# One softmax step for two tiles of queries over two PSUM banks, in a decoder layer on eight cores

### Which function is being tuned?

```
scores = einsum('bhqd,bhkd->bhqk', qs, ks) * SCALE
attn   = softmax(scores, axis=-1)
out    = einsum('bhqk,bhkd->bhqd', attn, v)
return out.reshape(b, t, H * VD) @ wo
```

### What does the change do?

The two banks become one tensor X of [128, 2, 512]. DVE takes one maximum over the last axis of both tiles (result [128, 2]), one reciprocal of [128, 2], and one multiplication of both tiles by the reciprocal, broadcast along the keys (a tensor_tensor where there were two tensor_scalar). The scores and the exponentials stay one for each tile. Waits count heads instead of tiles.

```diff
             def scores(n, t):
                 if n:
-                    pe.wait_ge(s["probs_done"], QT * (n - 1) + t + 1)
+                    pe.wait_ge(s["probs_done"], n)
...
             def turn(n, t):
-                pe.wait_ge(s["probs_done"], QT * n + t + 1)
+                pe.wait_ge(s["probs_done"], n + 1)
...
             def softmax(n, t):
-                act.wait_ge(s["max_done"], QT * n + t + 1)
+                act.wait_ge(s["max_done"], n + 1)
...
-            def row_max(n, t):
-                dve.wait_ge(s["scores_done"], QT * n + t + 1)
-                dve.tensor_reduce(neg_max[:, n % 2, t:t + 1], S[t][:, :], AX.X, ALU.max, negate=True)\
+            def row_max(n):
+                dve.wait_ge(s["scores_done"], QT * (n + 1))
+                dve.tensor_reduce(neg_max[:, n % 2, :], kept["both"][:, :, :], AX.X, ALU.max, negate=True)\
                    .then_inc(s["max_done"], 1)
 
-            def normalise(n, t):
-                dve.wait_ge(s["exp_done"], QT * n + t + 1)
-                dve.reciprocal(inv[:, n % 2, t:t + 1], total[:, n % 2, t:t + 1]).then_inc(s["inv_done"], 1)
-                dve.wait_ge(s["inv_done"], QT * n + t + 1)
+            def normalise(n):
+                dve.wait_ge(s["exp_done"], QT * (n + 1))
+                dve.reciprocal(inv[:, n % 2, :], total[:, n % 2, :]).then_inc(s["inv_done"], 1)
+                dve.wait_ge(s["inv_done"], n + 1)
                 if n:
-                    dve.wait_ge(s["turned"], QT * (n - 1) + t + 1)
-                dve.tensor_scalar(probs[:, t, :], S[t][:, :], inv[:, n % 2, t:t + 1], None, ALU.mult)\
+                    dve.wait_ge(s["turned"], QT * n)
+                dve.tensor_tensor(probs[:, :, :], kept["both"][:, :, :],
+                                  inv[:, n % 2, :].unsqueeze(2).to_broadcast([P, QT, T]), ALU.mult)\
                    .then_inc(s["probs_done"], 1)
...
             def period(n):
                 split_turned(n, 0)
-                if n + 1 < H:
-                    row_max(n + 1, 0)
                 split_turned(n, 1)
                 if n + 1 < H:
-                    row_max(n + 1, 1)
+                    row_max(n + 1)
...
-                if n + 1 < H:
-                    normalise(n + 1, 0)
                 if n:
                     split_values(n - 1)
...
                 if n + 1 < H:
-                    normalise(n + 1, 1)
+                    normalise(n + 1)
...
-        kept["X"] = m.banks("X", QT)
+        both = ctx.enter_context(nc.psum_tensor("X", [P, QT, 512], F32))
+        kept["both"], kept["X"] = both, [both[:, t, :] for t in range(QT)]
```

More of the change, by code:

```diff
@@ L950, in _ @@
             split_k(0)
[L951 to L954, removed]
+            row_max(0)
+            normalise(0)
             dve.wait_ge(s["rows_kept"], 1)
```

### Where does the old version spend its time?

The page is one execution under the profiler, slowest core; times in us unless marked ns, Lnnn a source line. Parts: engine busy times, 40 slices in busy tenths (PEclk is TensorE's granted clock), DMA queues, the critical chain, the costliest instruction groups (busy, mean ns, idle before and its releaser), DMA issues. The chain is left out here.

```text
span 293.5 us, 4346 instructions; the slowest of 8 cores (286.5 to 293.5 us)
## 1 busy us (share of the span) xinstructions
PE 263.0 (90%) x1477; PEld 213.4 (73%) x1477; DVE 207.9 (71%) x404; ACT 166.4 (57%) x339; POOL 141.4 (48%) x101
## 2 busy tenths in 40 slices
PE   5396878999999999999987999999889998999992
PEld 5395456787678777887775776646779978999992
DVE  0468898957677898989984443745645999984634
ACT  2157788865748686868776624324637464432332
POOL 1223248765291848775926565222322566643320
PEclk9999799999999999999999999659999999888887
DMA  5991115407236111121004066200013656552001
GB/s 96 277 302 45 46 26 187 146 16 210 73 107 189 41 70 38 73 56 52 2 1 143 2 142 186 112 2 0 0 43 129 211 200 218 160 146 71 2 0 71
DMA packets 15154, 28.55 MB, mean 97 GB/s; under 512 B 2614, under 2 KB 5366, under 8 KB 15132
## 3 DMA queue, kind: packets, MB, share of 16 engines
q1 hardware_dynamic: 15132, 28.27, 32.0%
HBM read 26.82 MB, written 0.52 MB: 93 GB/s over the span
## 5 line engine op out<-in xcount | busy, mean ns | idle before, releaser
L1631 PE MATMUL GU<-xT_hi,gu_hi 128*128 128x256 f32 x112 | 29.6, 294 | 2.1 <-issue 1.6
L1007 POOL TENSOR_TENSOR wvo_lo<-wvo_raw,wvo_hi 128x1280 fp32r<-128x1280 f32 x8 | 23.5, 2942 | 14.6 <-ACT wvo_hi L632 14.6
L643 ACT ACTIVATE X<-X,neg_max 128x512 f32<-128x512 f32 x32 | 21.1, 660 | 15.2 <-DVE neg_max L847 14.5
L1631 PE MATMUL GU<-xT_hi,gu_lo 128*128 128x256 f32 x112 | 29.4, 292 | 0.0
L1512 POOL TENSOR_TENSOR gu_lo<-gu_raw,gu_hi 128x1536 fp32r<-128x1536 f32 (+1 forms) x8 | 25.3, 3168 | 8.1 <-ACT gu_hi L1502 5.7
L861 DVE TENSOR_TENSOR pT_lo<-TR,pT_hi 128x512 fp32r<-128x512 f32 x32 | 21.8, 682 | 6.0 <-ACT pT_hi L650 5.8
L1631 PEld LDWEIGHTS GU<-xT_hi,gu_hi 128*128 128x128 f32 x112 | 22.8, 204 | 3.2 <-issue 2.0
L856 DVE TENSOR_SCALAR probs<-X,inv 128x512 f32<-128x512 f32 x32 | 24.0, 751 | 1.1
L233 POOL TENSOR_TENSOR q_lo<-q_rot,q_hi 128x512 fp32r<-128x512 f32 x8 | 10.2, 1277 | 27.5 <-ACT q_hi L614 27.5
L1895 POOL TENSOR_TENSOR fh_lo<-h,fh_hi 128x256 fp32r<-128x256 f32 x12 | 9.3, 772 | 29.4 <-DVE fh_hi L1779 29.4
L1631 PEld LDWEIGHTS GU<-xT_hi,gu_lo 128*128 128x128 f32 x112 | 22.9, 204 | 0.2
(11 more groups left out here) (370 smaller groups left out, 820.1 us busy)
## 6 DMA issues: line engine op xcount, KB each, us to landing
gu_raw<-in_wgu_dram SPq DMA_DIRECT2D x6, 1024.0 KB, 7.5
wvo_raw<-in_wvo_dram SPq DMA_DIRECT2D x8, 640.0 KB, 4.1
dn_raw<-in_wdn_dram SPq DMA_DIRECT2D x6, 512.0 KB, 5.3
wqk_raw<-in_wqk_dram SPq DMA_DIRECT2D x8, 320.0 KB, 6.9
stage<-in_xwkv_dram SPq DMA_DIRECT2D x2, 1024.0 KB, 6.6
stage<-in_x_dram SPq DMA_DIRECT2D x2, 512.0 KB, 10.1
stage<-in_xwq_dram SPq DMA_DIRECT2D x1, 1024.0 KB, 6.9
stage<-in_xwo_dram SPq DMA_DIRECT2D x1, 1024.0 KB, 5.0
```

The costliest lines, as they stand in the source:

```text
L643: act.activation(S[t][:, :], S[t][:, :], ACT.Exp, bias=neg_max[:, n % 2, t:t + 1], scale=1.0, accum_out=total[:, n % 2, t:t + 1]).then_inc ...
L1007: pool.tensor_tensor(wvo_lo[:, j % 2, :], wvo_raw[:, j % 2, :], f32(wvo_hi[:, j % 2, :]), ALU.subtract)\
L1631: mm = pe.matmul(GU[k % 2 * HT + a][:, u * NQ:(u + 1) * NQ], lhsT, rhs, start=i == 0, stop=i == len(steps) - 1)
```

### What were the times without the change?

| | |
|---|---|
| median of 3 runs | 293.7 us (292.78 to 294.73) |
| the profiled execution's own span | 293.5 us, slowest core (286.5 to 293.5 over the cores) |
| busy: PE, DVE, ACT, POOL | 90%, 71%, 57%, 48% of the span |
| stretch 60 to 110 us: PE, DVE, ACT busy | 49.09, 37.90, 32.62 us of 50; granted clock 1.00 |
| stretch 110 to 160 us: PE, DVE, ACT busy | 45.62, 43.08, 36.48 us of 50; granted clock 1.00 |

### What was predicted before the run?

PE's stream bounded the loop before; after, a serial softmax loop of 8.35 us a head against 7.57 sets the end. 11.7 us over 15 heads plus 4 us of odd jobs gives 293.7 + 15.7 = 309.4 us, range 301 to 320.

### What happened to the run time?

New time over old: 1.073, so slower.

| | before | after |
|---|---|---|
| median, runs taken in turn on one chip | 294.98 us | 315.62 us |
| ratio of the times | | 1.073, 95% interval 1.066 to 1.079 |
| the profiled execution's own time, span of its slowest core | span 293.5 us | time 314.34 us, span 312.6 us |
| the loop, median of 8 cores | 112.4 us | 134.2 us |

The loop is the time from the first transposes of head 0 to the first transposes of head 15 in the profiled execution, read on each core from the starts of the transposes; it is the best measure of the change, since the rest of the kernel is the same.

The account below looks back on a forecast made before the run.

Parts of the forecast that it names:

- TensorE is full before, so the softmax just fits: Loop before the change: PE fills nearly all of a 7.57 us head period, and the head's softmax just fits.
- The new loop is 8.35 us: Head loop after, first transposes to first transposes: copy, exponentials, normalisation, remainder and joint operations, all serial, 8.35 us together.
- The loop is 0.78 us longer than before, 11.7 us over 15 heads: Per head, the new serial loop exceeds the old 7.57 us period by 0.78 us; 11.7 us over 15 heads.
- The odd jobs cost, with all, 4 us: End of some heads: DVE and ACT jobs (context keys, weight splits) now precede the remainders starting the loop; 4 us for all.
- The other side: Softmax loop: cheap joint operations fit it below 7.57 us, saved DVE time shortens heads where DVE was behind; 291 us, faster 0.04.

### Why the time rose by 7% and the prediction held in direction and range

The forecast was a loss of 15.7 us and 309.4 us in all; the loss was 20.6 us, 315.62 us in all.

**The main cause.** The change made the softmax of a head one serial loop over both tiles: remainders and joint maximum on DVE, both exponentials on ACT, joint normalisation on DVE, then TensorE. Before, the tiles were half a head apart, and DVE worked on one while ACT worked on the other. TensorE, which had filled the loop, now waits 20.3 us for the probabilities, and the loop over 15 heads grew from 112.4 to 134.2 us. With the two tiles' steps put together, but a maximum and a multiplication still for each tile and only the reciprocal joint, the loop already took 122.7 us (kernel 1.029 of before); joining them, with a lower clock in some heads, gave the rest. The joint maximum alone cost 8.5 us of loop, the joint normalisation alone 10.0. What the joining saved, 2.4 us of maxima and 4.4 us of multiplications over the kernel, was off the limiting path.

**TensorE is full before, so the softmax just fits.** Right on the average: the prediction took a head for 7.57 us throughout. But the heads are uneven, as core 0 shows (us from first transposes to first transposes; after's granted clock fell in heads 0 to 2, 10 and 13):

| head | 0 | 1 | 2 | 3 | 4 | 5 | 6 | 7 | 8 | 9 | 10 | 11 | 12 | 13 | 14 |
|---|---|---|---|---|---|---|---|---|---|---|---|---|---|---|---|
| before | 8.47 | 5.09 | 9.78 | 8.46 | 10.06 | 8.46 | 7.67 | 7.18 | 7.51 | 7.19 | 7.40 | 6.59 | 6.27 | 6.48 | 5.46 |
| after | 10.14 | 8.98 | 11.31 | 9.16 | 9.79 | 9.17 | 8.67 | 8.49 | 8.17 | 8.50 | 9.63 | 8.22 | 8.17 | 8.43 | 8.17 |

**The new loop is 8.35 us.** Right in size: at the full clock late heads took 8.17 to 8.50 us, and its steps came as read: 2.43 us until the second tile's copy ended (2.37 forecast), 1.57 from exponential to exponential, 1.01 to the multiplication; the joint operations took 1.21 and 1.22 us (1.36 at most forecast). That the whole loop fits has some luck in it: VectorE's own stream, which the sum did not follow, is as long (in a late head its second remainder started 2.46 us after the first transposes, where the copy ended at 2.43).

**The loop is 0.78 us longer than before, 11.7 us over 15 heads.** This is the step that was mis-sized. The measured growth is 1.45 us a head, 21.8 in all. Of it 18.2 came at the full clock (heads with a granted clock of 1.00 add up to 130.4 us after and 112.2 before), and about 3 of these belong to the odd jobs below; that leaves some 15 us against 11.7. An average was set against an average, but a head lasts at least the longer of TensorE's stream and the softmax loop: short heads of before were lifted (5.09 to 7.54 at the full clock, the last four from 5.46 to 6.59 up to 8.2), and long ones, at 8.46 to 10, could not give that back. The last four heads alone grew by 8.2 us. Heads 3 and 5 even grew from 8.46 to 9.17 us, more than either: in them the second exponential stands on ScalarE behind a copy that waits for TensorE (0.55 us in head 5), and TensorE's long stream and the joint normalisation come one after the other.

**The odd jobs cost, with all, 4 us.** Right in kind and near in size: with the side jobs that VectorE does at the end of heads 4 to 12 moved into its wait for the exponentials, heads 7 and 9, which follow such jobs, fell from 8.48 to 7.53 us and the loop by 3.2 us. The move also changed the jobs: the subtraction of a mean took 0.69 us there and 1.33 to 1.80 behind the normalisation. The picture of the loop needs a correction too: in the late heads it goes through VectorE's whole stream as well as through the transposes and their copy. Splitting only the multiplication in two, so that the transposes start 0.47 us sooner behind the reciprocal, left the late heads at 8.18 and 8.51 us.

**Not forecast: the clock.** TensorE's granted clock fell in some heads, where before it fell on two cores in heads 0 and 1 alone. With further matmuls, of a product that the layer does not have, put into TensorE's waits it stayed at 1.00 from head 1 on, and the loop was 3.2 us shorter.

**Given back, and not forecast.** From the first transposes of head 15 to the end the cores took 134.0 us after and 137.1 before (medians). 1.6 to 2.0 us of this lie ahead of the cross attention's first query product, which followed 17.2 us behind those transposes before (on six cores) and 15.2 to 15.6 after. Four cores, at 133.4 to 133.6 us, also had a shorter stretch at the low clock later on (10.2 us, where before mostly had 13.7), and three with 17.1 us took 136.0 to 138.1. Why was not tried and stays open. These 3 us are why the kernel lost 20.6 us and not more, and they brought the measured loss nearer to the 15.7 us forecast: that is luck, as the loop alone grew by 6 us more than that.

**The other side**, that VectorE's saved time shortens heads where it was behind, showed in none: only head 4 of core 0 got shorter, by 0.27 us, and its stretch before varied from 9.73 to 10.57 over the cores.

### What carries over to other kernels?

Two tiles that are half a step apart are a pipeline between engines. Joining their operations saves the fixed part of an operation on one engine (here 0.15 us for each pair of maxima, and 0.06 where the two had stood side by side) and makes every other engine wait for both tiles; do it only where the longer serial loop still stays below the limiting engine's stream in the shortest period, not in the average one. Where a serial loop can't be avoided, place an engine's side jobs in its wait and not behind the operation that others wait for.

### What did the runs show of the hardware?

The granted clock fell inside a loop in which TensorE was busy most of the time (6.32 of 8.20 us in the head before one fall, 4.97 of 7.54 in the head before another), and where it did differs from core to core: head 10 on core 0, heads 12 and 13 on core 4. In the low stretches successive 512-column matmuls start 0.43 us apart, as here (timeline of after, core 0), against 0.23 at the full clock of 2.4 GHz:

```profile
162.57 0.63 PE L385 MATMUL X<-k_lo,q_hi 128*128 128x512 f32 x1
163.00 0.63 PE L385 MATMUL X<-k_hi,q_lo 128*128 128x512 f32 x1
163.43 0.63 PE L433 MATMUL Y<-wvo_hi,o_hi 128*128 128x512 f32 x1
```

That is the lower level, 1.2 GHz. The Trainium skill (TensorE: Matmul & The Clock Gate, "Wait — 56ns, not 53.3ns?") states 426.7 ns from start to start at 512 columns for the cold array and 215.7 for the warm one; the trace agrees with the first, and is some 15 ns above the second.

What a fall cost depended on where it came. It was most in head 2, where TensorE's stream is the limit: 1.53 us (11.31 against 9.78 with the waits filled). In head 10 on core 0 (clock 0.84) it began with the first transposes, the second tile's scores started 2.90 us after them and not 1.54, and the head took 9.63 us where others took 8.17. In head 13 on core 0 (0.80) it began between the two tiles' transposes, the second scores started at 2.03, and the head took 8.42 us where the one core with a clock of 1.00 took 8.19.

VectorE's subtraction of a mean (a scalar_tensor_tensor of 128x512) took 0.69 us in each of the five heads of the kernel with the jobs moved, where GpSimd stood idle beside it or overlapped by at most 0.12 us, and 0.93 to 1.82 us in after, where a GpSimd operation ran beside it for all or part of that. In the kernel with the joint normalisation alone, five such operations took 0.69 us beside GpSimd too, so GpSimd's being at work is not the whole of it, and the cause was not tested.
